# Two transformer blocks on one core: the recurrence's last norms run inside the experts' stage, the experts' weights are loaded with the recurrence, the value bias is added by VectorE

### What is the reference?

```python
def block0_attention(x):                       # x: (2, 2048, 256), H = 16 heads, d = 16
    x_act = tanh(x)
    static_out = einsum('bld,ed->ble', x_act, W)
    q = k = to_heads(x_act); v = to_heads(static_out)
    # per head, along L:  S = lam*S;  u = beta*(v_t - S^T k_t);  S += k_t u^T;  o_t = S^T q_t
    y = static_out + from_heads(gated_delta_rule(q, k, v, lam, beta, d))
    return (y - mean(y)) * rsqrt(var(y) + 1e-5) * ln_gamma + ln_beta

def block0_experts(xf):                        # 8 experts of width 128
    idx, w = gate(xf)                          # sigmoid scores, 2 of 4 groups, 2 of 8 experts
    return sum(w_e * (silu(xf @ gate_e.T) * (xf @ up_e.T)) @ down_e.T for e in range(8))

def block1_attention(x):                       # softmax attention; v = x @ wv_w.T + wv_b
    ...
    vx = x @ wv_w.T + wv_b
    ...

x = x + block0_attention(layernorm(x))
x = x + block0_experts(layernorm(x))
x = x + block1_attention(layernorm(x))
x = x + block1_ffn(layernorm(x))
```

### What does the change do?

Of stage d, the raw store and load of tile pair 15, the norms of tile pairs 13 to 15 and the moments of the sums of pairs 12 to 15 leave the stage and are issued in stage m by four functions that stage d returns; the tiles and semaphores that they use stay allocated through m. In m, SyncE and GpSimd begin with them; VectorE and ScalarE have them in parts, between and after the first scores and in the first experts. The root of the second norm is taken in two parts: tile pairs 0 to 11 first, 12 to 15 in the fourth expert. The weights of m (the experts', the value and query projections, the value bias) are loaded by SyncE early in stage d, right ahead of the loop over tile pairs. The value bias, so far a matmul with one row, 4 for each group, is broadcast to 128 partitions and added by VectorE when it evicts the values, which ScalarE did.

```diff
+def load_experts(nc, sp, T, W):
+    gw, wg, wu, wd, wv, wa, w_loaded, o_loaded = ...
+    sp.dma_start(gw[:], W["gwT"].rearrange("(k p) e -> p k e", p=P)).then_inc(w_loaded, 16)
+    for k in range(KC):
+        sp.dma_start(wg[:, k], W["wgT"][k * P:(k + 1) * P]).then_inc(w_loaded, 16)
+        sp.dma_start(wu[:, k], W["wuT"][k * P:(k + 1) * P]).then_inc(w_loaded, 16)
+    sp.dma_start(wd[:], W["wdT"]).then_inc(w_loaded, 16)
+    sp.dma_start(wv[:], ...); sp.dma_start(wa[:], ...)
+    sp.dma_start(T["vbias"][:], W["wv_b"].to_broadcast([P, D])).then_inc(o_loaded, 16)
@@ phase_d, sync
             load_rows(2)
+            load_experts(nc, sp, T, W)
             for i in range(NI):
...
-            store_raw(NI - 1)
-            load_raw(NI - 1)
@@ phase_d, gpsimd
-            for i in range(NI + 3):
+            for i in range(NI):
                 if i + 2 < NI:
                     decayed(i + 2)
-                if 1 <= i <= NI:
+                if i >= 1:
                     scale_raw(i - 1)
-                if 2 <= i < NI + 2:
+                if i >= 2:
                     steps(i - 2)
-                if 3 <= i:
+                if i >= 3:
                     add_output(i - 3)
@@ phase_d, vector
-            output(NI - 2)
-            of_output(NI - 2)
-            of_residual(NI - 4)
-            output(NI - 1)
-            of_output(NI - 1)
-            of_residual(NI - 3)
-            of_residual(NI - 2)
-            of_residual(NI - 1)
@@ phase_d, scalar
             keep_raw(NI - 1)
-            normalize(NI - 3)
-            normalize(NI - 2)
-            normalize(NI - 1)
@@ phase_d, end
+    def finish_sync(sp):
+        store_raw(sp, NI - 1)
+        load_raw(sp, NI - 1)
+    def finish_pool(pool):
+        scale_raw(pool, NI - 1)
+        steps(pool, pch, NI - 2)
+        add_output(pool, pch, NI - 3)
+        steps(pool, pch, NI - 1)
+        add_output(pool, pch, NI - 2)
+        add_output(pool, pch, NI - 1)
+    def finish_vector(dve, part):
+        if part == 0:
+            output(dve, NI - 2); of_output(dve, dch, NI - 2); of_residual(dve, dch, NI - 4)
+        elif part == 1:
+            output(dve, NI - 1); of_output(dve, dch, NI - 1); of_residual(dve, dch, NI - 3)
+        elif part == 2:
+            of_residual(dve, dch, NI - 2)
+        else:
+            of_residual(dve, dch, NI - 1)
+    def finish_scalar(act, part):
+        normalize(act, NI - 3 + part)
@@ phase_m, sync
+            finish_sync(sp)
             sp.dma_start(gbias[:], ...)
             sp.dma_start(low[:]...)
-            (the eight loads that load_experts now has, and vbias to one partition)
@@ phase_m, vector
+            def keep_v(g):
+                dve.wait_ge(v_done, g + 1)
...
+                v.tensor_tensor(vst[:, :, :, 0:d].rearrange("p h t e -> p t h e"), psV.rearrange("p j (h e) -> p j h e", h=H),
+                                vbias[:].rearrange("p (h e) -> p h e", h=H).unsqueeze(1).to_broadcast([P, GT, H, d]), ALU.add).then_inc(v_kept, 1)
-            rstd(v, ch, mv2[:], ve2[:], ti2[:], tj2[:], tt2[:], rs2[:], nm2[:]).then_inc(stats2, 1)
-            ch.link(v.memset(ones[:], 1.0))
-            dve.sem_inc(staged, 1)
+            roots2(0, TPB - LATE)                  # LATE = 4
+            finish_vector(dve, 0)
             dve.wait_ge(p_loaded, 32)
             scores(0)
             choice()
             shares(0)
+            finish_vector(dve, 1)
             for k in range(NG * NE + 1):
                 g, e = k // NE, k % NE
                 if k < NG * NE:
                     hidden(k)
                 if k >= 1:
                     combine(k - 1)
+                if 1 <= k < 3:
+                    finish_vector(dve, k + 1)
+                if k == 3:
+                    roots2(TPB - LATE, TPB)
+                if e == 6 and g >= 1:
+                    keep_v(g - 1)
...
+            keep_v(NG - 1)
@@ phase_m, gpsimd
+            finish_pool(pool)
             ch.link(g_.memset(vst[:], 0.0))
@@ phase_m, scalar
-                    if e == 6 and past:
-                        keep_v(g - 1)
...
             normalize2(0)
-            act.wait_ge(staged, 2)
+            finish_scalar(act, 0)
             keep2(0)
             exps(0)
+            finish_scalar(act, 1)
             for g in range(NG + 1):
                 for e in range(NE):
...
+                    if k == 0:
+                        finish_scalar(act, 2)
@@ phase_m, tensor, values(g)
                 for j in range(GT):
                     for k in range(KC):
-                        t.matmul(psV[:, j], xoT[:, k, j * P:(j + 1) * P], wv[:, k], start=(k == 0), stop=False)
-                    last = t.matmul(psV[:, j], ones[:], vbias[:], start=False, stop=True)
+                        last = t.matmul(psV[:, j], xoT[:, k, j * P:(j + 1) * P], wv[:, k], start=(k == 0), stop=(k == KC - 1))
```

More of the change, by code:

```diff
@@ L525, in _, with phase_d @@
                 back(u)
-def phase_d(nc, T, W, kv, tn, uu):
+def load_experts(nc, sp, T, W):
+    gw, wg, wu, wd, wv, wa, w_loaded, o_loaded = T["gw"], T["wg8"], T["wu8"], T["wd8"], T["wv"], T["wa"], T["w_loaded"], T["o_loaded"]
+    sp.dma_start(gw[:], W["gwT"].rearrange("(k p) e -> p k e", p=P)).then_inc(w_loaded, 16)
[3 more added lines that the diff above has]
+    sp.dma_start(wd[:], W["wdT"]).then_inc(w_loaded, 16)
+    sp.dma_start(wv[:], W["wvT"].rearrange("(k p) n -> p k n", p=P)).then_inc(o_loaded, 16)
+    sp.dma_start(wa[:], W["wa"].rearrange("(k p) n -> p k n", p=P)).then_inc(o_loaded, 16)
+    sp.dma_start(T["vbias"][:], W["wv_b"].to_broadcast([P, D])).then_inc(o_loaded, 16)
+def phase_d(nc, T, W, kv, tn, uu, kept):
     X, ident, lam_c, decay, push, w1, mv2 = T["X"], T["ident"], T["lam_c"], T["decay"], T["push"], T["ksq"], T["mv2"]
@@ L536, in phase_d @@
         sb = lambda n, s, dt=F32: c.enter_context(nc.sbuf_tensor("d_" + n, s, dt))
+        kb = lambda n, s, dt=F32: kept.enter_context(nc.sbuf_tensor("d_" + n, s, dt))
         ps = lambda n, s: c.enter_context(nc.psum_tensor("d_" + n, s, F32))
-        sem = lambda n: c.enter_context(nc.semaphore("d_" + n))
-        kn = sb("kn", [P, RN, B, H, 2 * d])
+        sem = lambda n: kept.enter_context(nc.semaphore("d_" + n))
+        kn = kb("kn", [P, RN, B, H, 2 * d])
+        ur = kb("ur", [P, 2, NW, D // 2])
+        un = kb("un", [P, 2, B, D]); tu = kb("tu", [P, B, D]); Y = kb("Y", [P, 2, B, D]); gam = kb("gam", [P, D])
+        st = [kb(f"st{i}", [P, B, 6]) for i in range(2)]; mv = kb("mv", [P, B, 2]); ti = kb("ti", [P, B], I32); tw = kb("tw", [P, B])
+        ve = kb("ve", [P, B]); tj = kb("tj", [P, B], I32); mneg = kb("mneg", [P, B]); rs1 = kb("rs1", [P, 2, B]); nm1 = kb("nm1", [P, 2, B])
         kg = sb("kg", [P, 2, NW, D])
@@ L542, in phase_d @@
         xt = sb("xt", [P, 2, B, QD, NW, WT])
-        us = sb("us", [P, 2, D // 2]); ur = sb("ur", [P, 2, NW, D // 2])
+        us = sb("us", [P, 2, D // 2])
         S = sb("S", [P, B, QD, 4 * d]); whole = sb("whole", [P, P])
-        un = sb("un", [P, 2, B, D]); tu = sb("tu", [P, B, D]); Y = sb("Y", [P, 2, B, D]); gam = sb("gam", [P, D])
-        st = [sb(f"st{i}", [P, B, 6]) for i in range(2)]; mv = sb("mv", [P, B, 2]); ti = sb("ti", [P, B], I32); tw = sb("tw", [P, B])
-        ve = sb("ve", [P, B]); tj = sb("tj", [P, B], I32); mneg = sb("mneg", [P, B]); rs1 = sb("rs1", [P, 2, B]); nm1 = sb("nm1", [P, 2, B])
         psX = [ps(f"psX{b}", [P, QD, P]) for b in range(B)]
@@ L576, in rows_of, with store_raw, load_raw @@
             return ap[t0:t0 + P]
+        dch, pch = Chain(nc.vector, chain), Chain(nc.gpsimd, pchain)
+        def store_raw(sp, i):
+            sp.wait_ge(raw_kept, i + 1)
+            for b in range(B):
+                dst = rows_of(uu, b, i).rearrange("(w t) n -> t w n", w=NW)
+                for qh in range(2):
+                    sp.dma_start(dst[:, :, qh * (D // 2):(qh + 1) * (D // 2)], ur[group(b, qh), i % 2]).then_inc(u_stored[i % 2], 16)
+        def load_raw(sp, i):
+            sp.wait_ge(u_stored[i % 2], 64 * (i // 2 + 1))
+            if i >= 2:
+                sp.wait_ge(scaled, i - 1)
+            for b in range(B):
+                sp.dma_start(un[:, i % 2, b], rows_of(uu, b, i)).then_inc(un_loaded[i % 2], 16)
@@ new lines, in scale_raw, with steps @@
+        def scale_raw(pool, i):
+            pool.wait_ge(un_loaded[i % 2], 32 * (i // 2 + 1))
+            if i >= 1:
+                pool.wait_ge(y_ready, i)
+            nc.gpsimd.tensor_tensor(tu[:].rearrange("p b (h e) -> p b h e", h=H), un[:, i % 2].rearrange("p b (h e) -> p b h e", h=H),
+                             w1[:].rearrange("p (b t) h -> p b t h", b=B)[:, :, i].unsqueeze(3).to_broadcast([P, B, H, d]), ALU.mult).then_inc(scaled, 1)
+        def steps(pool, ch, i):
+            pool.wait_ge(begun, i + 1)
+            r, rs = tj[:].bitcast(F32), rs1[:, i % 2]
+            for _ in range(3):
+                ch.link(nc.gpsimd.tensor_tensor(tw[:], r, r, ALU.mult))
```

(155 more changed lines are left out.)

1 line of the change is left out of this document (removed).

### What does the profiler show before the change?

The page is one execution under the profiler, slowest core; times in us unless marked ns, Lnnn a source line. Parts: engine busy times, 40 slices in busy tenths (PEclk is TensorE's granted clock), DMA queues, the critical chain, the costliest instruction groups (busy, mean ns, idle before and its releaser), DMA issues. The chain is left out here.

```text
span 2919.1 us, 51009 instructions
## 1 busy us (share of the span) xinstructions
PE 2487.4 (85%) x17586; PEld 1160.2 (40%) x17736; DVE 2016.9 (69%) x3774; ACT 1447.0 (50%) x1827; POOL 317.6 (11%) x652
## 2 busy tenths in 40 slices
PE   4604689849999967999999999999999999996787
PEld 3403567625655531333232332323323323323666
DVE  6477333335545529899898998989989989953455
ACT  4401233322343320666666666666666666674443
POOL 2400134421211220000000000000000000002000
PEclk9755797869999985999999999999999999998999
DMA  3343554310211221100101010100101010100000
GB/s 130 123 126 79 150 157 125 103 57 1 66 43 36 72 70 44 47 20 26 31 16 31 16 30 17 30 25 22 30 16 30 16 31 16 30 5 6 15 22 22
DMA packets 127953, 140.70 MB, mean 48 GB/s; under 512 B 27489, under 2 KB 103522, under 8 KB 127074
## 3 DMA queue, kind: packets, MB, share of 16 engines
q1 hardware_dynamic: 127714, 137.43, 16.6%
HBM read 82.43 MB, written 54.53 MB: 47 GB/s over the span
## 5 line engine op out<-in xcount | busy, mean ns | idle before, releaser
L1384 DVE TENSOR_REDUCE e_mx<-e_psM 128x1 f32<-128x512 f32 x2048 | 1315.5, 686 | 136.3 <-PE e_psM L1496 129.6
L1471 ACT ACTIVATE e_Pt<-e_psS 128x1024 f32<-128x1024 f32 x1024 | 993.0, 1021 | 530.9 <-PE e_psS L1505 527.6
L1496 PE MATMUL e_psM<-e_XS,e_QS 96*128 96x512 bf16 x2048 | 725.7, 394 | 35.1 <-DMA e_XS<-xp 25.4
L1505 PE MATMUL e_psS<-e_QS,e_XS 128*128 128x512 bf16 x1898 | 581.2, 382 | 25.3 <-issue 15.3
L1516 PE MATMUL e_psO<-e_Pt,e_Vh 128*32 128x512 f32 x4096 | 547.1, 606 | 0.7 <-ACT e_Pt L1471 0.7
L1496 PEld LDWEIGHTS e_psM<-e_XS,e_QS 96*128 96x128 bf16 x2048 | 198.3, 97 | 675.0 <-DVE e_mx L1384 471.2
L1505 PEld LDWEIGHTS e_psS<-e_QS,e_XS 128*128 128x128 bf16 x2048 | 197.9, 99 | 218.8 <-ACT e_Pt L1471 28.3
L1147 ACT ACTIVATE m_sg<-m_psG 128x512 f32<-128x512 f32 x64 | 38.2, 597 | 278.5 <-PE m_psG L1203 278.5
L1516 PEld LDWEIGHTS e_psO<-e_Pt,e_Vh 128*32 128x32 f32 x4096 | 80.8, 108 | 216.0 <-issue 214.4
L1446 POOL TENSOR_TENSOR e_M<-e_mneg,e_one 128x16 bf16<-128x16 f32 x32 | 7.1, 221 | 1452.9 <-DVE e_mneg L1389 1452.9
L1007 DVE TENSOR_TENSOR m_hh<-m_psU,m_sg 128x512 f32<-128x512 f32 x64 | 44.2, 691 | 146.4 <-PE m_psU L1203 146.3
(11 more groups left out here) (236 smaller groups left out, 2359.8 us busy)
## 6 DMA issues: line engine op xcount, KB each, us to landing
e_QS<-qp SPq DMA_DIRECT2D x192, 64.0 KB, 2.5
e_XS<-xp SPq DMA_DIRECT2D x192, 64.0 KB, 2.6
kv<-a_vs SPq DMA_DIRECT2D x8, 1024.0 KB, 5.2
d_kn<-kv SPq DMA_DIRECT2D x32, 256.0 KB, 3.1
d_kg<-kv SPq DMA_DIRECT2D x64, 128.0 KB, 2.6
d_tbd<-tn SPq DMA_DIRECT2D x128, 64.0 KB, 2.1
vx<-m_vst SPq DMA_DIRECT2D x8, 1024.0 KB, 6.3
e_Vh<-vx SPq DMA_DIRECT2D x32, 256.0 KB, 2.8
```

Of the source, the lines that this page charges most:

```text
L1384: v.reduce_max(mx[r % 2][:, t, q:q + 1], psM[place(t * NQC + q) % MB][:], AX.X).then_inc(max_used, 1)
L1471: a.activation(Pt[kt % 2][:, half * 2 * QC:(half + 1) * 2 * QC], psS[half][:].rearrange("p a c -> p (a c)"), ACT.Exp, scale=float(d) ** -0 ...
L1496: t_.matmul(psM[at % MB][:], QS[r % RING][0:KR, t * P:(t + 1) * P], XS[r % RING][0:KR, q * QC:(q + 1) * QC], start=True, stop=True).then_i ...
L1505: last = t_.matmul(psS[half][:, q], XS[r % RING][:, kt * P:(kt + 1) * P], QS[r % RING][:, q0:q0 + QC], start=True, stop=True)
```

### How fast was the old version?

| | us |
|---|---|
| median of 3 runs (lowest, highest) | 2913.27 (2907.66, 2918.67) |
| the profiled execution's own time | 2921.22 |
| its span in the profile | 2919.1 |

### Faster or slower?

Run time went down by 1.5%.

| | kernel before | changed kernel |
|---|---|---|
| median, us (lowest, highest) | 2913.32 (2907.66, 2918.67) | 2869.78 (2867.23, 2875.28) |
| ratio, 95% interval | | 0.9847 [0.9826, 0.9868] |
| profiled execution: own time, span, us | 2921.22, 2919.1 | 2869.79, 2867.6 |

A forecast was written before the change was run, and what follows sets the result against it. TensorE was taken as latency-bound from stage d to m, itself the limit in m, with a ScalarE and GpSimd chain holding the stores at m's end. 25 + 17 + 6 - 3 = 45 us, so 2868 us, range 2853 to 2885.

The forecast's parts named there:

- Boundary: From stage d to m: first normalised tiles near 594, gate products some 30 us earlier, part given back, 25 us net gain.
- the jam: Start of m: pair 15's norm exposes about 1 us on VectorE; ScalarE's wait for GpSimd's root stalls TensorE about 5 us.
- Bias: Experts' stage: bias matmuls take 0.62 us a tile, 2.5 a group, on TensorE's busy path; 17 us gain in seven groups.
- End of the experts' stage: Last group of m: GpSimd's last pair should end near 1080 instead of 1085.9; 6 us gain, eighth group's bias included.
- the named mechanism: Last group of m: ScalarE no longer waits for the values ahead of the middle parts; with the bias within it, 6 us.
- Early load: Stage d: 3.4 MB of weights queue ahead of the second tile pair's windows; 1 to 5 us of stall, 3 in the sum.
- The rival, a clock that stays down through the recurrence: Stage d: the stall lowers TensorE's clock for most of 63 steps, about 1.45 us each; about 2950 us, 2 in 100.
- The slow end that the prediction had read: End of stage d, kernel before: 214 matmuls took 23 us at clock 0.51, against 369 in 20 us at 1.00.

### Why was the prediction right, with two terms off that cancel?

The forecast was 2868 us, from 25 us at the boundary between the recurrence's and the experts' stage, 17 us for the value bias, 6 us at the end of the experts' stage and 3 us lost to the early load. Measured were 2869.78 us, 43.5 less than before (ratio 0.9847 [0.9826, 0.9868]).

**The main cause is two gains of nearly equal size, both on TensorE's path.** The boundary gave 23.6 us and the removed bias matmuls 22; the end of the experts' stage gave 6.5, and the early load took back 6 to 10. In sum 42 to 46 us, by stretches of single traces, against 43.5 and 41.7 in two comparisons of medians.

- *Boundary: 25 us forecast, 23.6 measured.* The way from the last value product of the recurrence to the first gate product of the experts fell from 47.17 to 17.84 us, 29.3 us, where the prediction had some 30. What the leftover norms give back was 5.7 us (the stretch of the experts took 406.87 us with all three parts and 401.13 with the bias part alone) where the prediction named about 1 and about 5 and took off 5, and the jam was the forecast one: ScalarE idle 8.32 us for GpSimd's root of the last tile pair, TensorE 3.04 us behind it, besides 1.25 us behind VectorE's first hidden product.
- *It took both parts of the change.* TensorE's row said that it waited 39.46 us for the weights. With the weights loaded early and nothing else, it waited 34.66 us for the normalised tiles instead, and the kernel became slower (2920.36 against 2912.69 us, ratio 1.002 [1.0004, 1.0036]). With the norms moved and nothing else it waited 22.75 us for the weights, and the kernel gained 4 to 5 us (0.9983 [0.9971, 0.9996]). So the pair is worth about 16 us by the times (43.5 to 44.6 us for all three parts less 27 to 29 for the bias part), while the two halves alone sum to 1 to 4 us lost. The releaser named in a row is the one that came last, and its wait is not what its absence would save.
- *Bias: 17 us forecast, 22 measured. This term was too small.* The prediction took the 0.62 us between a bias matmul and the next value matmul as its worth. But the value matmuls beside it were slower too: a tile took 1.66 us with the bias and 0.865 without, so 0.79 us a tile, 3.18 a group (6.64 to 3.46 us) and 22 us in seven groups. With this part alone the kernel took 2885.31 us against 2912.69 (0.9901 [0.9883, 0.992]), 27 to 29 us with the end of the stage. Leaving the bias out altogether while ScalarE kept the eviction gave the same in the seven groups (22.9 us) and 2887.72 us in all: removing the matmuls is the gain, not relieving ScalarE. Why a bias matmul slows the value matmuls beside it no run shows. The Trainium skill says, in "TensorE: Matmul & The Clock Gate", section "LDWEIGHTS (loading the stationary operand)", that the time of a weight load goes with its columns and not with its rows; the trace agrees: 182 ns for the bias' one row and 190 ns for 128 rows, 128 columns each. So its one row saved the bias matmul next to nothing in the weight load.
- *End of the experts' stage: 6 us forecast, 6.5 measured.* Both halves of the named mechanism show. GpSimd's last pair started 21.2 us after the last addition to x began, instead of 26.9. With the bias left out and ScalarE still evicting, it started after 23.6: the missing matmuls give 3.2 us, and the conversions that no longer stand behind the eviction on ScalarE 2.5.
- *Early load: 3 us of loss forecast, 6 to 10 measured. This term was too small too.* The sum held only the wait itself, at 1 to 5 us. It was 4.19 us in one profile of the changed kernel, 7.42 in another and 5.72 with the weights alone. The matmuls right behind it ran at the lower clock, 1.08 us for a batch that takes 0.65. The first twelve steps of the recurrence took 43.9 and 47.7 us in the changed kernel and 44.6 with the weights alone, against 37.6 to 38.1 in the four kernels that load late and 37.9 with the nine loads spread over later tile pairs. The Trainium skill names idle gaps between bursts of matmuls as what drops TensorE's throughput ("TensorE: Matmul & The Clock Gate", section "Why this matters for your kernels"); the trace agrees, with 0.65 before the wait and 1.08 behind it.
- *The rival, a clock that stays down through the recurrence,* did not happen: over the recurrence, from 343 to 586 us, the changed kernel was granted 0.89 in one profile and 0.86 in the other, the kernel before 0.83. Two steps behind the wait at most were longer, then the pace was back. The slow end that the prediction had read, 0.51 from 563 to 586, belonged to that profile of the kernel before: the changed kernel had 0.93 there.

The two errors, 5 us too little gain and 3 to 7 us too little loss, cancelled. That is luck: the forecast total is nearer, 1.8 us off, than its terms deserve.

What stays open: the shares of single stretches come from one profile each, and the same code of the recurrence took 227.9 us in one profile and 236.9 in another, with the clock at half in two stretches of the slow one. Why those stretches fell to half wasn't tested. For the same reason it is open whether the early load costs anything behind the first twelve steps: the 51 steps after them took 192.6 to 195.1 us with it, 189.7 to 190.2 in three kernels without it and 198.9 in the kernel before. Spreading the loads gave 2866.66 us against 2873.02, with intervals that overlap (0.9849 [0.9826, 0.9873] and 0.9854 [0.9834, 0.9873]), so its gain is not shown.

### What carries over to other kernels?

When an engine's wait ends with a DMA, look at what the next waiter would be before pricing an earlier load: here it was 34.66 us behind 39.46, and only removing both paid. Price an instruction on a saturated engine by the period of the whole group with and without it, not by its own row. Loads issued ahead of a loop that lives on small transfers in the same queue are not free: here 6 to 10 us in its first twelve steps. Put between later iterations they left these steps alone, though the whole time did not show the gain.

### What did the runs show of the hardware?

- A matmul with one row of contraction was no shorter than a full one, 426 ns against 399 on average for 256 float32 columns, and its neighbours came more slowly: value matmuls alone came at 3.46 us for 16, with a bias pair after every four at 6.64 us for the group. Four value matmuls took 1.06 us in such a group and 0.865 alone.
- One wait has an echo. In a chain of steps of 3.1 us, the step with the 7.42 us wait took 10.5, the next two 4.7 and 4.2 before the pace returned; the batch that takes 0.65 us took 1.08 in the first two of them. A step at the lower clock throughout took 4.7 us.
- The last matmuls before a stage's end can run at either clock: the same bias pair took 0.69 us in the kernel before and 1.22 us with the weights alone, and the stretch to the next stage 50.2 and 56.1 us. In kernels without these matmuls, with VectorE evicting, it was 43.4 to 43.8 us in four profiles.
